# Key and value projections of a fused attention and expert kernel in pairs, with a second PSUM bank

**Profiler page.** One profiled execution on the slowest core, in us unless ns is written; L12 is line 12 of the kernel. 1 busy time (PEld: TensorE's weight loads), 2 busy tenths in 40 slices (PEclk: granted clock), 3 DMA queues, 4 the chain that ended last, 5 costly groups with the idle time before them and its releaser, 6 DMA issues.

```text
span 534.0 us, 8049 instructions
## 1 busy us (share of the span) xinstructions
PE 494.9 (93%) x2588; PEld 284.3 (53%) x2588; DVE 415.5 (78%) x748; ACT 234.5 (44%) x366; POOL 64.1 (12%) x74
## 2 busy tenths in 40 slices
PE   0366799999999999999999999999999999999997
PEld 0345355554545454545545455545455545888875
DVE  5976988788878887888788788778787754768876
ACT  1555644445445545444554544454545431343000
POOL 3633611011001100110020011001100000000000
PEclk9998999999999999999999999999999999999999
DMA  8900000000010001000100100010000500000011
GB/s 218 223 23 1 1 1 1 29 22 22 2 50 0 20 0 50 0 20 8 41 20 0 49 0 20 0 50 0 20 0 21 175 4 20 22 1 0 1 40 40
DMA packets 30115, 16.26 MB, mean 30 GB/s; under 512 B 14696, under 2 KB 28016, under 8 KB 30096
## 3 DMA queue, kind: packets, MB, share of 16 engines
q1 hardware_dynamic: 29920, 15.88, 10.3%
q0 software_dynamic: 176, 0.14, 0.4%
HBM read 14.83 MB, written 1.11 MB: 30 GB/s over the span
## 4 chain that ended last, share of the span: by engine, by line
PE 88%; DVE 7%; ACT 2%; DMA 1%; issue 1%; SPq 0%; DVEq 0%; ACTq 0%
PE psum L917 22%; PE psum L929 22%; PE psum L881 17%; PE psum L1072 8%; PE psum L964 5%; PE psum L890 4%; PE psum L904 4%; PE psum L940 3%; DMA attn_T<-in_ctx_dram 1%; DVE bn L556 1%; DVE probs L566 1%; DVE probs L658 1%; PE psum L1097 1%; PE psum L974 1%; PE psum L953 1%
## 5 line engine op out<-in xcount | busy, mean ns | idle before, releaser
L437 ACT ACTIVATE probs<-psum 128x1024 f32<-128x1024 f32 x128 | 124.2, 1022 | 49.2 <-PE psum L917 49.1
L917 PE MATMUL psum<-q_sb,kT_sb 64*128 64x512 f32 x512 | 127.2, 615 | 2.7 <-ACT probs L437 2.7
L667 DVE TENSOR_TENSOR psum_acc<-psum_acc,probs 128x1024 f32<-128x1024 f32 x96 | 118.3, 1233 | 10.7 <-DVE probs L658 1.6
L929 PE MATMUL psum<-probs,v_sb 128*64 128x512 f32 x512 | 124.2, 605 | 0.0
L658 DVE TENSOR_SCALAR probs<-probs 128x1024 f32<-128x1024 f32 x128 | 89.9, 703 | 37.2 <-ACT probs L437 37.1
L881 PE MATMUL psum<-wkv_h,ctxT_h 128*128 128x256 f32 x256 | 76.7, 299 | 1.9 <-DVE rope_b L627 1.9
L929 PEld LDWEIGHTS psum<-probs,v_sb 128*64 128x64 f32 x512 | 31.0, 136 | 84.9 <-issue 83.8
L881 PE MATMUL psum<-wkv_l,ctxT_h 128*128 128x256 f32 x256 | 72.8, 284 | 0.0
L881 PE MATMUL psum<-wkv_h,ctxT_l 128*128 128x256 f32 x256 | 72.7, 284 | 0.0
L917 PEld LDWEIGHTS psum<-q_sb,kT_sb 64*128 64x128 f32 x512 | 44.0, 186 | 42.6 <-issue 33.9
L410 ACT COPY kT_sb<-psum 128x256 f32<-128x256 f32 x64 | 23.9, 374 | 79.5 <-PE psum L890 79.5
(11 more groups left out here) (117 smaller groups left out, 526.8 us busy)
## 6 DMA issues: line engine op xcount, KB each, us to landing
rden_b<-rden_scratch SPq DMA_DIRECT2D x32, 128.0 KB, 2.8
attn_T<-in_ctx_dram SPq DMA_DIRECT2D x4, 512.0 KB, 9.8
w_raw<-in_L_xattn_Wkv_dram SPq DMA_DIRECT2D x16, 128.0 KB, 2.2
W_nat<-in_L_ffn_W_dram SPq DMA_DIRECT2D x1, 2048.0 KB, 8.5
x_sb<-in_x_dram SPq DMA_DIRECT2D x2, 512.0 KB, 7.5
w_raw<-in_L_xattn_Wq_dram SPq DMA_DIRECT2D x8, 128.0 KB, 2.2
wo_sb<-in_L_xattn_Wo_dram SPq DMA_DIRECT2D x1, 1024.0 KB
cosT<-in_L_xattn_cos_dram SPq DMA_DIRECT2D x4, 128.0 KB, 4.1
```

Source lines behind the costliest of these rows:

```text
L437: nc.scalar.activation(probs[:, j % P_SLOTS, :, :], scores[j % 2], ACT.Exp, scale=SCALE).then_inc(exp_done, 1)
L667: nc.vector.tensor_tensor(psum_acc[:, b_, :], prev, chunk, ALU.add).then_inc(summed, 1)
L917: last = nc.tensor.matmul(scores[j % 2][:, h, :], kT_sb[head_rows(h), b_, j * PART:(j + 1) * PART], q_sb[head_rows(h), b_, :], start=True, ...
L929: last = nc.tensor.matmul(o_ps[64 * h:64 * h + 64, :], v_sb[:, b_, j, h * DHEAD:(h + 1) * DHEAD], probs[:, j % P_SLOTS, h, :], start=(j == ...
```

**Timings so far.**

| | before |
|---|---|
| time, median of 3 | 535.94 us (534.57 to 535.95) |
| the profiled execution's own time | 535.83 us |
| its span | 534.0 us |
| TensorE matmuls (PE) busy | 494.9 us, 93% |
| VectorE (DVE) busy | 415.5 us, 78% |
| ScalarE (ACT) busy | 234.5 us, 44% |
| GpSimd (POOL) busy | 64.1 us, 12% |
| PE in the chain that ended last | 88% |
| DVE in that chain | 7% |

**Computes.**

```python
# cross attention: 16 heads of 64, batch 2, 512 queries, 1024 keys, width 256
lat = layer_norm(latents, ln_lat_g, ln_lat_b)
ctx = layer_norm(context, ln_ctx_g, ln_ctx_b)
q = (lat @ Wq).reshape(b, n, HEADS, DHEAD).transpose(0, 2, 1, 3)
kv = ctx @ Wkv
k, v = jnp.split(kv, 2, axis=-1)
k = k.reshape(b, s, HEADS, DHEAD).transpose(0, 2, 1, 3)
v = v.reshape(b, s, HEADS, DHEAD).transpose(0, 2, 1, 3)
k = apply_rope(k, cos[None, None], sin[None, None])
attn = jnp.einsum('bhnd,bhsd->bhns', q, k) * scale
attn = jnp.clip(attn, -11.0, 11.0)
attn = jax.nn.softmax(attn, axis=-1)
out = jnp.einsum('bhns,bhsd->bhnd', attn, v)
out = out.transpose(0, 2, 1, 3).reshape(b, n, INNER)
return out @ Wo + bo
...
x = x + _L0_xattn_ref(_layernorm(x, axis=-1), ctx_1024, ...)
x = x + _L0_ffn_ref(_layernorm(x, axis=-1), ...)   # 8 experts, one chosen per token, capacity 128
```

**Change tried.** The second and fourth piece of a unit are projected into the bank `QUERIES` instead of `VALUES`. Quarters 0 and 2 project two pieces one after the other, and quarters 1 and 3 project none. The rotated keys are transposed four blocks at a time, in quarter 0 (the second half of this unit) and quarter 2 (the first half of the next), and ScalarE copies them in one instruction of 512 columns. The queries of the next unit are projected in quarter 2 instead of 1. VectorE rotates two pieces in quarters 0 and 2. The waits follow the new sharing of banks, and the prologue does its four projections and two key transposes in the same new order.

```diff
--- before
+++ after
+        def piece_bank(p):
+
+            return VALUES if p % 2 == 0 else QUERIES
...
             # ScalarE
             def copy_v(w, bw, p):
                 act.wait_ge(kv_done, PIECES * w + p + 1)
                 nc.scalar.copy(v_sb[:, bw, 2 * p:2 * p + 2, :],
-                               psum[:, VALUES, 2 * PW:4 * PW].rearrange("p (t n) -> p t n", t=2)).then_inc(v_copied, 1)
-
-            def copy_kt(w, bw, p):
-
-                act.wait_ge(kt_done, PIECES * w + p + 1)
-                nc.scalar.copy(kT_sb[:, bw, 2 * p * PART:(2 * p + 2) * PART], psum[:, KEYS, 0:2 * PART]).then_inc(kt_copied, 1)
+                               psum[:, piece_bank(p), 2 * PW:4 * PW].rearrange("p (t n) -> p t n", t=2)).then_inc(v_copied, 1)
+
+            def copy_kt(w, bw, half):
+
+                act.wait_ge(kt_done, 2 * w + half + 1)
+                nc.scalar.copy(kT_sb[:, bw, half * BANK:(half + 1) * BANK], psum[:, KEYS, :]).then_inc(kt_copied, 1)
...
                     if jj == 0:
-                        copy_kt(u, b_, PIECES - 1)
                         if before:
                             copy_den(u - 1, bw)
-                    elif after:
-                        copy_kt(w, bw, jj - 1)
-                    if jj == 1 and after:
+                        copy_kt(u, b_, 1)
+                    if jj == 2 and after:
+                        copy_kt(w, bw, 0)
                         copy_q(w, bw)
-                    if after:
+                    if jj % 2 == 0 and after:
                         copy_v(w, bw, jj)
+                        copy_v(w, bw, jj + 1)
...
             # VectorE, rope and unit
-                src = psum[:, VALUES, 0:2 * PW].rearrange("p (a f c) -> p a f c", f=2, c=DHEAD // 2)
+                src = psum[:, piece_bank(p), 0:2 * PW].rearrange("p (a f c) -> p a f c", f=2, c=DHEAD // 2)
...
-                if above_zero(t - 1):
-                    dve.wait_ge(kt_done, t - 1)
+                if p >= 2:
+                    dve.wait_ge(kt_done, 2 * w + 1)
+                elif above_zero(w):
+                    dve.wait_ge(kt_done, 2 * w)
...
-                    if after:
+                    if after and jj % 2 == 0:
                         rope(w, jj)
-                    elif jj >= 2:
+                        rope(w, jj + 1)
+                    elif not after and jj >= 2:
                         add_part(jj - 2)
...
             # TensorE
             def project_kv(w, bw, p):
 
-                if above_zero(PIECES * w + p):
-                    pe.wait_ge(rope_terms, 2 * (PIECES * w + p))
-                bank = psum[:, VALUES, :].rearrange("p (c t n) -> p c t n", c=2, t=2)
+                if p % 2 == 0:
+                    if above_zero(PIECES * w + p):
+                        pe.wait_ge(rope_terms, 2 * (PIECES * w + p - 1))
+                elif p == 1:
+                    pe.wait_ge(q_copied, w + 1 if isinstance(w, int) and w == 0 else w)
+                    if above_zero(w - 1):
+                        pe.wait_ge(den_copied, w - 1)
+                else:
+                    pe.wait_ge(q_copied, w + 1)
+                    pe.wait_ge(rope_terms, 2 * (PIECES * w + p - 1))
+                bank = psum[:, piece_bank(p), :].rearrange("p (c t n) -> p c t n", c=2, t=2)
...
-            def turn_keys(w, bw, p):
-
-                pe.wait_ge(k_summed, PIECES * w + p + 1)
-                if above_zero(PIECES * w + p):
-                    pe.wait_ge(kt_copied, PIECES * w + p)
-                for t in range(2):
-                    last = nc.tensor.transpose(psum[:, KEYS, t * PART:(t + 1) * PART], k_rot[:, p % 2, t * PW:(t + 1) * PW],
-                                               ident[:, :])
+            def turn_keys(w, half):
+
+                pe.wait_ge(k_summed, PIECES * w + 2 * half + 2)
+                if above_zero(2 * w + half):
+                    pe.wait_ge(kt_copied, 2 * w + half)
+                for t in range(4):
+                    last = nc.tensor.transpose(psum[:, KEYS, t * PART:(t + 1) * PART],
+                                               k_rot[:, t // 2, t % 2 * PW:(t % 2 + 1) * PW], ident[:, :])
                 last.then_inc(kt_done, 1)
...
                     if jj == 0:
                         if before:
-                            sum_probs(u - 1, bw)
-                        turn_keys(u, b_, PIECES - 1)
-                    elif after:
-                        turn_keys(w, bw, jj - 1)
+                            sum_probs(u - 1, bw, u + 1)
+                        turn_keys(u, 1)
...
-                    if jj == 1 and after:
+                    if jj == 0 and after:
+                        pe.wait_ge(w_split, 2 * (iw + 1))
+                    if jj == 2 and after:
+                        turn_keys(w, 0)
                         project_q(iw, w, bw)
-                    if after:
-                        if jj == 0:
-                            pe.wait_ge(w_split, 2 * (iw + 1))
+                    if after and jj % 2 == 0:
                         project_kv(w, bw, jj)
-                    else:
+                        project_kv(w, bw, jj + 1)
+                    elif not after:
```

More of the change, by code:

```diff
@@ L476, in _ @@
             inverse_roots(4, slice(0, NTB))
+            scale_turned(1, 2)
             copy_kt(0, 0, 0)
-            scale_turned(1, 2)
             copy_v(0, 0, 3)
-            copy_kt(0, 0, 1)
             scale_turned(1, 3)
-            copy_kt(0, 0, 2)
             for g in range(CTX_TURNS, TURNS):
@@ L863, in turn_rows @@
                     if TURN_BANKS[g] == QUERIES:
-                        pe.wait_ge(q_copied, 1)
+                        pe.wait_ge(rope_terms, 2 * PIECES)
                 for n in range(4):
@@ L896, in project_q @@
                 pe.wait_ge(w_split, 2 * (i + 1))
-                if above_zero(w - 1):
-                    pe.wait_ge(den_copied, w - 1)
+                if above_zero(w):
+                    pe.wait_ge(rope_terms, 2 * (PIECES * w + 2))
                 cols = slice(bw * N, (bw + 1) * N)
@@ L911, in score @@
                     pe.wait_ge(q_copied, u + 1)
-                if j % 2 == 0:
-                    pe.wait_ge(kt_copied, PIECES * u + j // 2 + 1)
+                if j % (ST // 2) == 0:
+                    pe.wait_ge(kt_copied, 2 * u + j // (ST // 2) + 1)
                 if above_zero(c - 1):
@@ L931, in weigh_values, with sum_probs @@
                 last.then_inc(av_done, 1)
-            def sum_probs(u, b_):
+            def sum_probs(u, b_, roped):
                 pe.wait_ge(summed, (ST - 1) * (u + 1))
@@ L937, in sum_probs @@
                     pe.wait_ge(den_copied, u)
-                    pe.wait_ge(q_copied, u + 1)
+                pe.wait_ge(rope_terms, 2 * PIECES * roped)
                 for h in range(2):
@@ L1006, in unit @@
                             pe.wait_ge(heads_normed, last_unit - 2)
-                            pe.wait_ge(kt_copied, PIECES * UNITS)
+                            pe.wait_ge(kt_copied, 2 * UNITS)
                             pe.wait_ge(rope_terms, 2 * PIECES * UNITS)
@@ L1017, in _ @@
             project_kv(0, 0, 1)
[L1018 to L1021, removed]
+            turn_rows(1, 0)
+            project_kv(0, 0, 2)
+            turn_rows(1, 1)
+            turn_keys(0, 0)
+            project_kv(0, 0, 3)
             turn_rows(1, 2)
-            turn_keys(0, 0, 2)
             turn_rows(1, 3)
@@ L1036, in _ @@
             unit(PAIRS - 1, last_unit, 1, after=False)
-            sum_probs(last_unit, 1)
+            sum_probs(last_unit, 1, UNITS)
             def turn_x1(g):
```

**Predicted.** The prediction took TensorE to bound the loop, busy for all 320 us of the window. Two merges a unit at 0.2 us over 15 units give 6 us, the start perhaps half a microsecond: 529.8 us, range 526.5 to 533.5.

**After the run.** The edit saved 1.5% of the run time.

The changed kernel takes 528.36 us (median of 4, 526.28 to 528.37) against 535.95 us for the kernel before (534.57 to 536.87): a ratio of 0.9847, with a 95% interval of 0.9822 to 0.9872, or 7.6 us less. The profiled execution is the fastest of the four, 526.28 us with a span of 524.5 us at a mean granted clock of 0.997; the other three took 528.36 to 528.37 us at 0.980 to 0.984. So the two traces lie 9.5 us apart, about 2 us more than the medians.

A forecast was written before the change was run, and what follows sets the result against it.

The forecast's parts named there:

- the 6 us that it worked out for the loop: Loop over head pairs: two merges a unit at 0.2 us each, over 15 units that project, save 6 us.
- the half microsecond that it allowed for the start: Start of the kernel: four-block key copies and fewer waits may add half a microsecond of gain.
- The gain of a merge: TensorE's loop: a merged projection block takes 3.44 us against 2 x 1.80, saving 0.16 us, up to 0.27.
- the guess that some of the time for the two extra transposes was a change of work too: Merged block in the loop: if part of the 0.2 us is also a change, a merge saves up to 0.27.
- Late clips, the feared rival: Second quarter: two ropes delay clips, weighted values wait 0.6 us a unit; kernel ends at 539 us; slower overall: chance 0.07.
- The direct change from weighted values to scores, the other doubt: Quarters without projection: this change, shown by no row, could also slow the kernel; no own size; slower overall: chance 0.07.

**Why the prediction came out right, and where its sum was wrong.**

The kernel took 528.36 us against 535.95 before, 7.6 us less; 529.8 us was forecast, within a range of 526.5 to 533.5. The forecast was 6.1 us less: the 6 us that it worked out for the loop, and hardly any of the half microsecond that it allowed for the start. Both were wrong, in opposite directions, and a loss near the end was not foreseen; that the time came out so near is in good part luck.

**The main cause of the gain is the start, not the loop.** With the prologue changed alone the kernel took 530.45 us, 5.4 us less than before; with the units changed alone it took 532.55 us, 3.3 us less. In the traces the gain of the prologue lies wholly ahead of the first unit's sums of probabilities: from there to the end that kernel took 449.3 us, as before. The half microsecond for the start is the step that failed. It was named for wider key copies and fewer waits, but not worked out from the waits of that stretch: TensorE waited there for 4.1 us on ScalarE's key copies, 1.9 us on the ropes of its single bank, 2.7 us on the first exponential and 0.8 us on a rope in unit 0. All four are gone in the trace after, with a new wait of 3.6 us for the normalised rows of x and one of 0.3 us for the copied queries in their place.

**How the start was tied.** The engines waited for each other in a ring. TensorE's second key turn waited for ScalarE's copy of the first (1.98 us); that copy stood in ScalarE's program behind a copy of values, for whose projection ScalarE waited 1.08 us, and behind a scaling of rows; ScalarE then waited 3.62 us for transposes of rows that stood in TensorE's program behind that turn and a projection; and TensorE's third key turn waited 2.16 us for a copy behind those rows. VectorE is tied in by the single bank: projections waited 1.35 and 0.60 us for its ropes, and the second rope had waited 1.74 us for ScalarE's copy of values. The runs separate the links. The second bank alone gave 3.2 us: the projections no longer waited for ropes, the wait for the first exponential fell from 2.7 to 0.8 us, and the waits for key copies stayed. Turning four key blocks at a time alone gave 1.8 us: it removed the 4.1 us for key copies but raised the waits for ropes from 1.9 to 2.6 us and met a new one of 1.4 us for x. Moving a single key copy ahead on ScalarE, with nothing else, gave 1.9 us. Both parts together gave 5.4 us, near the 5.0 of the two one by one.

The Trainium skill, "Perfetto Trace Analysis", section Matmul Optimizations, asks that all eight PSUM banks be used. The kernel before uses all eight over its run, but in the prologue the bank of the queries lay idle between their copy, done at 35.7 us, and the last turns of rows from 50.36 us. The run that puts two projected pieces there agrees with the page, with its 3.2 us.

**The gain of a merge: the mechanism was right, its size too large.** A merged block of four transposes and 24 projection matmuls was worked out at 3.44 us and measured 3.46, against 3.60 for two blocks apart. That is 0.14 us, but the sum was then done with 0.2, on the guess that some of the time for the two extra transposes was a change of work too and would go. It did not go: four transposes take 54.45 - 54.04 = 0.41 us from the first to the projections, and two took 0.19. What a merge saves is only the longer steps of the first and the last projection matmul, 0.20 and 0.21 us where the others take 0.12. A unit fell from 24.71 to 24.44 us, 0.27 us, so 15 units give 4.0 us instead of 6. This is a second term mis-sized.

The Trainium skill, "TensorEngine Tiling (Array Packing)", section Key Properties, says that a change of tiling mode drains the engine. The trace is in line with it: from the last projection matmul to the first of the 64-row scores it takes 0.21 us, where 0.12 is usual between projection matmuls.

**Late clips, the feared rival, did not show in the loop.** VectorE needs more than TensorE's 3.79 us in a quarter without projections, but the lag was made up in the next. In all 16 units the weighted values waited for a clip once, for 0.85 us, and for a reason that had not been thought of. In both kernels SyncE issues the 2 MB load of the expert weights when the last query projection is done, and right behind it the transfers of the sums of the third unit from the end. That projection moved from the second quarter to the third, so the transfers went out 14.5 us behind their sums and not 8.9. VectorE's reciprocal, which had waited 0.21 us for them, waited 3.99 us, with the clips behind it in program order. With the load issued after those transfers the wait was gone and the kernel took 526.46 us. The direct change from weighted values to scores, the other doubt, cost nothing: the scores start 1.87 us behind the weighted values, as the key transposes did before.

**Given back at the end.** The lead in the traces, by which the changed kernel reaches the same point earlier, shrinks by 0.65 us in the unit of that wait, and by 0.44 us more between the next key turn and the first output projection: 431.57 to 432.67 us before, 421.56 to 423.10 after. Half of the 0.44 is the two more blocks turned there, work only put off; the other half is a longer wait for the last key copy, 0.88 us and not 0.66, which is now twice as wide and stands behind the copy of the sums. The loss at the wait is shown by the run with the load moved: from the first unit's sums to the end it took about 0.9 us less. The longer copy is read from the two traces only.

**What to carry to other kernels.**

A change to a steady loop that also reorders the prologue has two terms, and the prologue's has to be read from its own waits; here a stretch of 50 us was worth more than 15 units of the loop. Where engines wait for each other in program order, removing one wait can pass part of it to the next link, so a list of waits gives a bound on the gain and not its size: here 4.1 us of waits removed gave 1.8. A transfer that depends on a moved piece of work moves with it, far from the loop too. And a merge saves what the changes between kinds of work cost at its two ends, not the work that moves along with it.

**What the runs showed of the hardware.**

TensorE's granted clock fell toward its lower level for a few microseconds in the prologue, at a place that moves from run to run. In the kernel before, TensorE was busy for 1.02 of the 3 us from 42 to 45, and its clock averaged 0.50 (1.2 of 2.4 GHz) from 45 to 48; in the kernel after it had no matmul from 42 to 45, and the clock averaged 0.83 from 45 to 48 and 0.60 from 48 to 51, where the first scores run. Eight score matmuls took 3.17 us at such a place in the run with the bank alone, and 1.99 us at full clock. So the dip cost time in either trace, in the kernel after more: its first sixteen score matmuls took 52.17 - 46.58 = 5.59 us, where 2 x 1.92 = 3.84 are needed at full clock; in the kernel before one projection took 2.22 us and not 1.52. This may also be the source of the 2 us between the changed kernel's executions (526.28 us at a mean clock of 0.997, 528.36 at 0.98), but only the fastest has a trace, and the mean clock does not order executions elsewhere: the kernel before took 534.40 us at 0.984 and 538.50 at 0.996. It stays open.
